# 768 instructions a tile: a wait on a long reached semaphore as filler in TensorE's program

## The edit

A helper issues 2n waits for `identb_ready` to be at least 1, which it has been since the first stage; the few words on the change call this n instructions, two waits in each. From iteration 2 to 97, 66 of them (60 in the iterations with the additional matmul, 145 in iteration 2) are put behind the four projection matmuls of q and k, about a quarter behind each: those of k get shares 0 and 1, those of q shares 2 and 3. Once, ahead of the last transposes of the first stage, 160 stand in one place. Nothing else is changed.

```diff
+        def idle(pe, n):
+
+            for _ in range(2 * n):
+                pe.wait_ge(identb_ready, 1)
+
...
                 elif what == "xT":
                     c = i[0]
+                    if c == NQC - 1:
+                        idle(pe, 160)
                     pe.wait_ge(x_norm, 4 * c + 4)
...
                 own = slice(P * t, P * t + P)
+                spare = (66 if n > 2 else 145) - 6 * turned_back(t)
+
+                def share(i):
+
+                    if on(n, 2):
+                        idle(pe, spare * (i + 1) // 4 - spare * i // 4)
...
                     project(0, 1)
+                    share(2)
                     wait(pe, qT_read, 2 * n)
                     project(0, 0).then_inc(q_proj, 1)
+                    share(3)
...
                     project(1, 0)
+                    share(0)
                     project(1, 1).then_inc(k_proj, 1)
+                    share(1)
```

## The program it belongs to

```python
def attn_layer(x, Wqkv, qs, ksc, Wo):
    q, k, v = jnp.split(x @ Wqkv, 3, -1)
    q, k, v = (sh(q), sh(k), sh(v))
    q = l2norm(q) * qs
    k = l2norm(k) * ksc
    q = q * cos * scale + rotate_half(q) * sin * scale
    k = k * cos * inv + rotate_half(k) * sin * inv
    out = local_attention(q, k, v)          # windows of 32, keys of this window and the one before
    return out.transpose(0, 2, 1, 3).reshape(b, n, INNER) @ Wo

def ffn_layer(x, g, bln, W1, b1, W2, b2):
    xn = (x - mu) / jnp.sqrt(var + 1e-05) * g + bln
    a, gate = jnp.split(xn @ W1 + b1, 2, -1)
    return a * gelu(gate) @ W2 + b2

x = x + layernorm(attn_ref(layernorm(x), Wq, bq, Wk, bk, Wv, bv, Wo, bo))
z = layernorm(x)
for i in range(6):
    z = attn_layer(shift_tokens(z), ...) + z
    z = ffn_layer(shift_tokens(z), ...) + z
x = x + layernorm(z)
```

## The kernel as it stood

| | before |
|---|---|
| median of 3 runs | 2437.41 us (2432.37 to 2439.87) |
| the profiled execution's own time | 2436.63 us |
| its span | 2434.8 us |
| PE busy | 2199.1 us, 90% |
| DVE busy | 2048.3 us, 84% |
| ACT busy | 1701.5 us, 70% |
| POOL busy | 1012.4 us, 42% |
| instructions in the records, all engines | 85303 |
| PE matmuls, PE weight loads | 36499, 36564 |
| chain of work that ended last | PE 29%, issue 27%, POOL 22%, DVE 16% |

### Profiler output for the unedited kernel

The page is one execution under the profiler, slowest core; times in us unless marked ns, Lnnn a source line. Parts: engine busy times, 40 slices in busy tenths (PEclk is TensorE's granted clock), DMA queues, the critical chain, the costliest instruction groups (busy, mean ns, idle before and its releaser), DMA issues.

```text
span 2434.8 us, 85303 instructions
## 1 busy us (share of the span) xinstructions
PE 2199.1 (90%) x36499; PEld 1431.9 (59%) x36564; DVE 2048.3 (84%) x2725; ACT 1701.5 (70%) x3482; POOL 1012.4 (42%) x562
## 2 busy tenths in 40 slices
PE   3689999997599999999999999999999999999994
PEld 2233333332367776777667766777767767677673
DVE  7588777775688998998988998898988988898994
ACT  1245667675378787777777777777777778787783
POOL 2500101000455455455455455555455455455450
PEclk8699999999799999999999999999999999999997
DMA  4400303001011112111211112111121111211110
GB/s 121 61 1 3 41 2 41 2 9 37 18 31 33 32 50 57 30 33 33 55 48 32 32 32 55 50 30 33 31 66 40 31 32 42 61 35 33 29 33 23
DMA packets 69751, 88.81 MB, mean 36 GB/s; under 512 B 23102, under 2 KB 38524, under 8 KB 69356
## 3 DMA queue, kind: packets, MB, share of 16 engines
q1 hardware_dynamic: 63238, 73.44, 11.8%
q0 software_dynamic: 5056, 8.73, 2.8%
q10 hardware_dynamic: 1080, 1.18, 0.3%
HBM read 28.56 MB, written 4.39 MB: 14 GB/s over the span
## 4 chain that ended last, share of the span: by engine, by line
PE 29%; issue 27%; POOL 22%; DVE 16%; ACT 5%; DMA 1%; POOLq 0%; ACTq 0%; DVEq 0%; SPq 0%
POOL arena L702 16%; POOL arena L708 6%; PE bank L967 5%; PE bank L927 4%; PE bank L949 4%; DVE arena L1378 3%; PE bank L1033 3%; PE bank L1027 3%; DVE arena L1257 3%; PE bank L1048 2%; ACT arena L809 1%; PE bank L1042 1%; PE bank L1055 1%; DVE arena L1438 1%; ACT arena L756 1%
## 5 line engine op out<-in xcount | busy, mean ns | idle before, releaser
L702 POOL TENSOR_TENSOR arena<-arena 128x1024 f32<-128x1024 f32 x192 | 539.3, 2809 | 186.0 <-ACT arena L784 183.8
L756 ACT ACTIVATE arena<-bank 128x512 f32<-128x512 f32 (+3 forms) x640 | 317.7, 551 | 219.2 <-PE bank L949 107.3
L1033 PEld LDWEIGHTS bank<-ident,arena 128*128 128x128 f32 x3072 | 337.8, 141 | 188.9 <-issue 116.1
L719 POOL TENSOR_TENSOR arena<-arena 128x1024 f32<-128x1024 f32 x96 | 182.3, 1899 | 627.9 <-ACT arena L784 627.9
L1033 PE MATMUL bank<-ident,arena 128*128 128x128 f32 x3072 | 423.3, 279 | 16.6 <-DVE arena L1391 8.2
L809 ACT ACTIVATE arena<-bank 128x512 f32<-128x512 f32 x768 | 414.4, 602 | 29.5 <-PE bank L1033 26.5
L1257 DVE TENSOR_REDUCE arena<-bank 128x1 f32<-128x1024 f32 (+7 forms) x384 | 335.5, 908 | 96.6 <-PE bank L930 51.3
L784 ACT ACTIVATE arena<-bank 128x1024 f32<-128x1024 f32 x192 | 195.3, 1017 | 293.3 <-PE bank L1027 292.4
L1027 PE MATMUL bank<-wqk,arena 128*128 128x512 f32 x768 | 376.6, 614 | 2.3 <-DVE arena L1349 2.1
L1378 DVE TENSOR_REDUCE arena<-arena 128x16 f32<-128x1024 f32 x192 | 233.4, 1216 | 151.7 <-POOL arena L708 146.5
L1371 DVE TENSOR_TENSOR arena<-bank,arena 128x1024 f32<-128x1024 f32 x192 | 234.0, 1219 | 8.0 <-ACT arena L784 5.1
(11 more groups left out here) (154 smaller groups left out, 3431.6 us busy)
## 6 DMA issues: line engine op xcount, KB each, us to landing
arena<-arena SPq DMA_DIRECT2D x768, 64.0 KB, 2.0
arena<-qk_parts POOLq DMA_DIRECT2D x54, 128.0 KB, 9.3
wqk<-in_L_ffn_Wqkv SPq DMA_DIRECT2D x12, 512.0 KB, 3.6
qk_parts<-arena SPq DMA_DIRECT2D x24, 128.0 KB, 2.9
wv<-in_L_ffn_Wqkv SPq DMA_DIRECT2D x6, 512.0 KB, 4.1
wo<-in_L_ffn_Wo SPq DMA_DIRECT2D x6, 512.0 KB, 3.9
w<-in_L_ffn_W SPq DMA_DIRECT2D x6, 341.0 KB, 2.9
out<-x SPq DMA_DIRECT2D x1, 1024.0 KB, 5.1
```

Source lines behind the costliest of these rows:

```text
L702: gp.tensor_tensor(rots[:, s], raw_qk[:, s], tab(l, t, s, 1).to_broadcast([P, H, DH]), ALU.mult).then_inc(done, 1)
L756: act.activation(ring[:, u % 8, lo:QC], bank[:, 4 + u % 3, lo:QC], ACT.Exp, scale=SCALE1).then_inc(exp_done, 1)
L1033: last = pe.transpose(bank[:, out + b, P * (i % 4):P * (i % 4) + P], src[:, i].rearrange("p h d -> p (h d)"), ident[:, :])
```

## Measured

New time over old: 1.079, so slower.

The changed kernel takes 2628.56 us (median; 2619.41 to 2632.34) against 2434.89 us: 1.079 times as long (95% interval 1.076 to 1.083), slower by 194 us. Forecast were 2394 us.

A forecast was written before the change was run, and what follows sets the result against it. The prediction took TensorE to bound the stack, busy 17.52 of 17.82 us in an iteration without a gap. It summed 2437 - 53 (gaps removed) + 10 (allowance) = 2394 us, range 2372 to 2445.

The forecast's parts named there:

- Step 1: Two runs of 128 small matmuls: TensorE waits for its own program, gaps without releaser of 28.1 and 24.9 us.
- Step 2: Whole iteration: with 768 instructions, three packets, the packet borders stand still and the gaps go, up to 53 us removed.
- the 10 us that the forecast allows for slips: Added to the sum for slips and for gaps that stay when a layer's weights load: 10 us.
- Step 3: Behind the projections of k and q: nothing is lost to the fillers, no term in the sum.
- Step 4: End of the first stage: nothing is lost to the 160 fillers, which stand before a wait of 10.77 us.
- Step 5: Both runs of small matmuls: the whole 53 us of gaps are gain.
- The rival that I named: Projections: fillers cost about 70 ns, half of each projection hides them; 2.7 us an iteration, near 2640 us; slower, chance 0.16.

The follow-up runs named there:

- q_only: The fillers behind k's projections left out of the changed kernel, the 33 behind q's kept; 2535.12 us, one run.

## Review

### Why the prediction was wrong

**The main cause.** I had forecast 2394 us; the changed kernel takes 2628.6. It is 194 us slower because a filler (an instruction that waits for a semaphore reached long ago) costs TensorE's sequencer 106 ns, where the sum of my forecast took nothing off for it, and because the sequencer is only 0.1 us ahead of the engine when it comes to the fillers behind k, so that they show nearly in full. From the start of k's first projection to the first matmul behind its fillers, an iteration takes 3.87 us in place of 1.85, in 94 iterations; the fillers behind q add 0.63 us. With the fillers behind k left out that stretch fell to 1.83 us; with all 66 spread in groups of 4 to 8 behind larger matmuls the kernel took 2423.6 us in place of 2628.6.

**Step 1, TensorE loses time waiting for its own program: right.** The gaps with no releaser in the two runs of 128 pairs of weight load and small matmul, the attention's values (28.1 us) and scores (24.9 us), came from the borders of the packets of 256 instructions in which the program arrives. The traces fit the size: 25 more packets for 6335 more instructions are 253 in each, and with borders counted in steps of 256 from the gap of iteration 4 (702 instructions an iteration, 708 with the additional matmul), the widest distance between two starts in the scores of the kernel before stands at the counted pair in 44 of the 45 runs that have one above 0.15 us. A border in the first half of a run showed nothing (1.27 to 1.29 us in the values of the kernel before); late in a run it was 1.1 us.

**Step 2, with 768 instructions an iteration, three packets, the borders stand still and the gaps go: right.** By counting, the borders came to stand near pair 57 of the values and pair 5 of the scores, and both runs fell to 1.27 us in every iteration from the fourth on. It is the place that does it: with the fillers spread out and all borders moved so that one stood at pair 115 of the values, 84.7 us of gaps came back; with half of the spread fillers, so that the borders wandered, 46 us. For the 10 us that the forecast allows for slips and for gaps at a layer's weights no run shows anything; with the borders at early pairs and the fillers spread 0.9 us of gaps were left.

**Step 3, nothing is lost to the fillers behind the projections of k and q: wrong, and it made the sign.** The sum of the forecast has no term for them. Behind that stood an estimate of mine: a share of 16 or 17 fillers has half of the 1.88 us of a projection to hide in, 0.94 us, or 0.94 / 17 = 0.055 us for each. No run shows a filler at that price, nor that the matmul in front is what covers it. The fillers are 106 ns apart, so the 33 behind k take 3.5 us against 1.88 us of cover. That is nearly all of k's 3.87 us; with the packet borders moved away from these fillers it was 3.58, so a border among them accounts for under 0.3 us. One wait or two in a filler makes no difference: with single waits the kernel took 2624.7 us. The cover was wrong too. I counted the matmul in front of the fillers; what went with their cost in these runs is how far the sequencer was ahead. Coming out of the scores, whose 128 pairs start within 1.27 us, 5 ns an instruction, it is ahead by 0.1 us: the two shares of k show nearly in full. Coming to q behind eight transposes it was ahead by 1.6 us in 73 of 92 iterations, and there the same number of fillers showed with 0.63 us only. With the fillers behind k left out the lead at q was 0.4 to 1.0 us, and those behind q cost 1.4 us (from q to the values 3.53 us in place of 2.15).

**Step 4, nothing is lost to the 160 fillers ahead of the stack, which stand before a wait of 10.77 us: wrong by size.** They took 17.3 us; the stack starts 7 us later.

**Step 5, the whole 53 us of gaps are gain: wrong for the case that I forecast, with the fillers hidden.** In the changed kernel TensorE's listed waits for other engines are 13 us in all from 700 us on, and the 0.76 us by which the two runs got shorter counted in full (the rest of the iteration changed by -0.02 us). With the same 66 fillers spread in groups of 4 to 8, so that the gaps were gone and the fillers covered, the iteration fell from 18.25 to 17.97 us, by 0.28, though the two runs got 0.72 us shorter. Part of what TensorE gained it waited for: 18.3 us of waits for the attention's output, which VectorE scales, where the kernel before had 1.9. VectorE is busy 16.0 of 17.8 us in an iteration, but it also waits 1.6 us an iteration for GpSimd (142 us in all), and which of the two holds TensorE back was not tried. With a gap of 1.12 us put back into each iteration, by moving the borders alone, the iteration grew by 0.43. So even a free alignment is worth 0.28 x 90 = 25 us here, by estimate; the spread version, whose one-off fillers start the values of iteration 4 by 11 us later, gained 10 us.

**The rival that I named had the right mechanism, and luck in its number.** I had written that it ends slower if a filler costs 70 ns and half of the projection hides it, near 2640 us (the 0.94 us of its sum are half of the 1.88 us of the earlier trace rows), and gave 0.16 to slower. The measured 2628.6 us come from other sizes: 66 fillers of 106 ns are 7.0 us an iteration in place of 4.6, of which 4.3 hid in place of 1.9, and both come to 2.7 us; that two errors cancel so closely is chance. The price had no row behind it, and with 66 fillers an iteration the whole gain hung on it: 53 / 94 = 0.56 us an iteration are worth 5 fillers of 106 ns.

### What to carry to other kernels

Before an instruction is used as filler, its price must be read off the sequencer by the distance of starts (here 106 ns, twice its recorded duration), and its cover by how far the sequencer is ahead where it stands: directly behind a run of small matmuls it was 0.1 us ahead. The gaps without a releaser late in the dense runs of small matmuls were borders of the program's packets here, 53 us in all, and moving the borders removed them; 4 to 8 fillers at a time behind larger matmuls left under 1 us of uncovered gaps in all. And taking gaps off the busiest engine brought less than their length, here 0.28 of 0.72 us an iteration.

### What the runs showed of the hardware

- A wait that is long fulfilled, as an instruction of its own, takes TensorE's sequencer 106 to 109 ns from start to start, with one wait or two in it; its record says 51 ns. The small matmuls and weight loads of a run come at 5 ns each (1.27 us for 127 pairs).
- A border between packets of the program cost nothing in the first half of a run of 128 pairs (1.27 us with and without it; in the scores 1.38 at pairs 56 to 71) and 1.1 us late in it (values of the kernel before, 2.36 to 2.49 us from pair 88 on), and with 33 fillers at the projections just ahead of the run the costly zone began some 24 pairs later (q_only, 1.69 us at pairs 104 to 111).
- The granted clock fell behind some of the gaps at k's projections. From 700 to 2500 us the changed kernel has 13 stretches at a granted clock of 0.50, 48 us in all; the kernel before has 2 with 7 us from 700 to 2380 us, behind which its pipeline runs empty; a kernel with the same fillers in each iteration, but all borders moved by 86 instructions, has none. The fall and the stretch behind it, in windows of 4 us (the granted clock is the third number from the end); in the first TensorE is idle for 1.00 us:

```profile
970.00:974.00 4.00, 3.00 (x12) 2.10 (x10) 1.01 (x3) 1.97 (x2) 2.04 (x2) 0.68 0.01 4
974.00:978.00 4.00, 4.00 (x15) 2.17 (x14) 3.97 (x5) 1.48 (x4) 2.18 (x1) 0.50 0.00 0
```

The 13 iterations with such a stretch take 21.34 us, the 79 others 19.86: about 19 us of the 190 by which the span grew. All 13 falls come 4.0 to 4.5 us after the start of k's first projection, so right behind the gaps at k, and both falls of the kernel before come right behind a gap of over 1.8 us in the scores. But most iterations have the gaps and no fall, and the kernel with the moved borders, whose k takes 3.58 us in place of 3.87, has no fall at all; what decides whether the clock falls was not tried.
